# Biases as two-row products on TensorE: the expert phase's second bias moves from VectorE to TensorE, the gradient phase's from 128 rows to 2

## The chip, the cores and the metric

The kernel runs on one core of one Trainium2 chip. The core has five engines with their own instruction queues, which wait for each other by semaphores: TensorE (PE in the profile: matmuls, with PEld its weight loads, which overlap them), VectorE (DVE), ScalarE (ACT), GpSimd (POOL) and SyncE (SP, which here only issues transfers). The metric is device time in microseconds (us), as the median of several executions. One execution was also profiled; its trace is what is read below.

## The reference, cut to what matters

A layer works on 8 x 1024 tokens of width 256. First a sliding-window attention block with a small memory network, which is updated by one step of gradient descent; then a top-2 mixture of 8 experts, of which each keeps at most 640 tokens per choice. All in float32.

```
def loss_fn(params):                       # gradient phase
    pred = silu(k_flat @ w1.T + b1) @ w2.T + b2
    return 0.5 * jnp.sum((pred - v_flat) ** 2)
...
for c in range(K):                         # expert phase, K = 2 choices, E = 8 experts
    hmid = jax.nn.relu(jnp.einsum('ecd,edf->ecf', xb, W1) + b1[:, None, :])
    yb = jnp.einsum('ecf,efd->ecd', hmid, W2) + b2[:, None, :]
    y = y + ytok * (prb * keep)[:, None]
```

The two biases that the change touches are `b1` of the gradient phase (1024 numbers, added to every row of the hidden layer) and `b2` of the expert phase (8 experts x 256 numbers, added to every row of an expert's output, which is then weighted by the token's probability).

## The kernel before

The program is four phases one after the other: attention (to 500 us of the span), gradient (to 1550 us), merge with routing (to 2133 us) and experts (to the end). Each phase has one instruction list per engine, in the order in which the code is written; no scheduler moves anything. Waits are on counted events: `x_done.at(i, b)` is the semaphore value that event `(i, b)` brings.

**Precision.** TensorE multiplies float32r operands. To keep float32 accuracy each operand is split into a high part and a rest, and a product is three matmuls (`matmul_split`, line 96): rest x high, high x rest, high x high, accumulated in one PSUM bank. ScalarE or VectorE makes the high part by a copy into float32r, VectorE the rest by a subtraction.

**Gradient phase.** 65 tiles of 128 rows are taken in pairs. `forward(p, b)` makes the hidden layer of a tile in two halves of 512 columns. Each half begins with a matmul of `ones` (128x128) with `b1_rows` (128 rows x 512 columns), line 909, which puts the bias into the bank: row 0 of `b1_rows` is the high part of the bias, row 1 its rest, and the other 126 rows are zero. Six matmuls of `matmul_split` follow. There are 130 halves. `b1_rows` and `ones` are made at the phase's start by six VectorE instructions (lines 1200 to 1211); the first matmul waits for the last of them.

**Expert phase.** 16 rounds, one per choice and expert. A round has 640 slots, as five blocks of 128 rows. On TensorE: `up` eight times (12 matmuls of 320 columns each), then `down` for the five blocks, each of 24 matmuls of 256 columns in two halves of 12, with the transposes of the next round's slots in between: down(0) first half, down(1) first half, eight transposes, down(0) second half, down(1) second half, two transposes, then down(2), down(3), down(4) whole. The five outputs share two PSUM banks in turn, so down(2) waits until VectorE has read output 0 (`y_made`).

On VectorE a round ends with: the rests of the next `w1` (line 2185), the rest of the next slots' first part (line 2208, which waits for ScalarE's copy of the eight transposes), `add_bias` (five instructions of line 2223: `rows += b2 * prob`, on the rows gathered from `out`), `weigh(0)` and `weigh(1)` (line 2230: `ys = ps_y * prob + rows`), the rest of the slots' last block, the slot numbers of the next round, and `weigh` 2 to 4. GpSimd gathers and scatters the rows by indirect transfers.

`b2` comes as a 128 x 2048 array, the same in all partitions (1 MB), in one transfer of line 2299.

Of the kernel before, what the change touches and what calls it, by code (L numbers as in the profile page):

```python
# [7 lines left out]
F32R = mybir.dt.float32r  # L8
# [5 lines left out]
P = 128  # L14
B, S, D = 8, 1024, 256
HID = 1024
# [775 lines left out]
def gradient_phase(nc, io, sems, shared, halves, g1, g2, b1n, b2n, first_xT, b1_in, chunk_in):  # L792
    with ExitStack() as ctx:
        made = []

        def sb(name, shape, dt=F32):
            return ctx.enter_context(nc.sbuf_tensor(name, shape, dt))
# [16 lines left out]
        w2_v = io["w2"].rearrange("(c p) n -> p c n", p=P)  # L814

        ident, row_scale, b2c = sb("g_ident", [P, P]), sb("mem_row_scale", [P, P]), sb("b2_col", [P, KC])
        b1 = shared.xT[1]
        b1_rows, ones = sb("b1_rows", [P, HID], F32R), sb("g_ones", [P, P], F32R)
        dz_sum = sb("dz_sum", [P, HID])
        db2 = sb("db2_parts", [P, KC, PAIRS])  # L820
        rates, b1c = sb("g_rates_sb", [P, 4]), sb("b1_col", [P, HC])
# [286 lines left out]
        def vector(e):  # L1108
# [89 lines left out]
                e.tensor_tensor(dst, bank("g1", p, t)[:], dst, ALU.add).then_inc(*g1_added(p, t))  # L1198

            dve.wait_ge(*b1_in.at(0))  # L1200
            e.memset(rest[0][:, 0:P], 1.0).then_inc(*bias_made(0))
            e.tensor_copy(b1_rows[:], b1[:]).then_inc(*bias_made(1))
            dve.wait_ge(*bias_made.at(0))
            e.tensor_copy(ones[:], rest[0][:, 0:P]).then_inc(*bias_made(2))
            dve.wait_ge(*bias_made.at(2))
            e.tensor_tensor(rest[0][:], b1[:], b1_rows[:], ALU.subtract).then_inc(*bias_made(3))
            dve.wait_ge(*bias_made.at(3))
            dve.wait_ge(*ident_in.at(0))
            e.tensor_scalar(rest[0][:], rest[0][:], ident[:, 1:2], None, ALU.mult).then_inc(*bias_made(4))
            dve.wait_ge(*bias_made.at(4))  # L1210
            e.scalar_tensor_tensor(b1_rows[:], b1_rows[:], ident[:, 0:1], rest[0][:], ALU.mult, ALU.add).then_inc(*bias_made(5))
            rest_xT(0)
            for p in range(PAIRS + 1):
                now, both, back = p < PAIRS, p < NPAIR, p >= 1
# [801 lines left out]
def expert_phase(nc, io, sems, shared, s1, s2, w1_in, w2_in):  # L2016
    with ExitStack() as ctx:
        made = []

        def sb(name, shape, dt=F32):  # L2020
            return ctx.enter_context(nc.sbuf_tensor(name, shape, dt))
# [4 lines left out]
        def signal(name, events, step=1, new=False):  # L2026
            made.append(Signal(sems, name, events, step, new))
            return made[-1]

        ident, b1 = sb("e_ident", [P, P]), sb("e_b1", [P, E, HC])  # L2030
        b2 = sb("e_b2", [P, E, D])
        w1h, w1l = shared.w1
        w2h, w2l = sb("e_w2_h", [P, HC, D], F32R), sb("e_w2_l", [P, HC, D], F32R)
        xs = [sb(f"slots{i}", [P, SB, ROW]) for i in range(2)]
# [23 lines left out]

        xT_done, up_done, y_done = signal("e_xT_done", halves_of), signal("up_done", ups), signal("e_y_done", rows_of)

        rows_made = signal("e_rows_made", rounds)
        empty_made, token_made, prob_made = (signal(n, rounds) for n in ("empty_made", "token_made", "prob_made"))
        w1_low, w2_low = signal("e_w1_low", halves_of), signal("e_w2_low", halves_of)
        xT_low, h_high, h_low = signal("e_xT_low", halves_of), signal("e_h_high", ups), signal("e_h_low", ups)
# [11 lines left out]
        def turn(i, b):  # L2076

            return ps_y[(SB * i + b) % 2][:, 0:D]

        def tensor(e):  # L2080
            pe = Engine(e)

            def transpose_slots(i, half):
                bs = chunks[half]
                n = len(bs)
                pe.wait_ge(*slots_in[i % 2].at(i))
                pe.wait_ge(*ident_in.at(0))
                pe.wait_ge(*(xT_low.at(i, 0) if half else xT_low.at(i - 1, 1)))
                for m in range(KC):
                    for a, b in enumerate(bs):  # L2090
                        x = e.transpose(ps_x[:, (m * n + a) * P:(m * n + a + 1) * P], xs[i % 2][:, b, m * P:(m + 1) * P], ident[:])
                x.then_inc(*xT_done(i, half))

            def up(i, t):
                mc, out = slice(t * P, (t + 1) * P), ps_z[t % 2]
                pe.wait_ge(*xT_low.at(i, 1))
                pe.wait_ge(*w1_low.at(i, KC - 1))
                pe.wait_ge(*h_full.at(*before(i, t, 2)))
                for s in range(2):
                    cols = slice(s * HALF, (s + 1) * HALF)  # L2100
                    x = matmul_split(e, out[:, s, 0:HALF], [(w1h[:, k, mc], w1l[:, k, mc]) for k in range(KC)],
                                     [(xh[:, k, cols], xl[:, k, cols]) for k in range(KC)])
                x.then_inc(*up_done(i, t))

            def down(i, b, half):
                rows_b, ks, out = slice(b * P, (b + 1) * P), range(4 * half, 4 * half + 4), turn(i, b)
                if half == 0:
                    n = SB * i + b - 2
                    pe.wait_ge(*y_made.at(n // SB, n % SB))
                pe.wait_ge(*h_low.at(i, ks[-1]))  # L2110
                pe.wait_ge(*w2_low.at(i, half))
                x = matmul_split(e, out, [(hh[:, k, rows_b], hl[:, k, rows_b]) for k in ks],
                                 [(w2h[:, k], w2l[:, k]) for k in ks], half == 0, half == 1)
                if half:
                    x.then_inc(*y_done(i, b))

            transpose_slots(0, 0)
            transpose_slots(0, 1)
            for i in rounds:
                for t in range(HC):  # L2120
                    up(i, t)
                down(i, 0, 0)
                down(i, 1, 0)
                if i + 1 < ROUNDS:
                    transpose_slots(i + 1, 0)
                down(i, 0, 1)
                down(i, 1, 1)
                if i + 1 < ROUNDS:
                    transpose_slots(i + 1, 1)
                for b in range(2, SB):  # L2130
                    down(i, b, 0)
                    down(i, b, 1)
# [46 lines left out]
        def vector(e):  # L2179
# [7 lines left out]
            def rest_w2(i, k):  # L2187
                r = slice(4 * k, 4 * k + 4)
                dve.wait_ge(*w2_high.at(i, k))
                e.tensor_tensor(w2l[:, r], s2[:, r], w2h[:, r], ALU.subtract).then_inc(*w2_low(i, k))  # L2190
# [24 lines left out]
                dve.wait_ge(*h_high.at(i, t))  # L2215
                e.tensor_tensor(hl[:, t], h[:], hh[:, t], ALU.subtract).then_inc(*h_low(i, t))

            def add_bias(i):
                dve.wait_ge(*rows_in.at(i, SB - 1))
                dve.wait_ge(*prob_made.at(i))  # L2220
                dve.wait_ge(*b2_in.at(0))
                for b in range(SB):
                    x = e.scalar_tensor_tensor(rows[:, b], b2[:, i % E], prob[i % 2][:, b:b + 1], rows[:, b], ALU.mult, ALU.add)  # L2223
                x.then_inc(*rows_made(i))

            def weigh(i, b):
                dve.wait_ge(*y_done.at(i, b))
                dve.wait_ge(*rows_made.at(i))
                dve.wait_ge(*rows_out.at(i - 1, SB - 1))
                e.scalar_tensor_tensor(ys[:, b], turn(i, b), prob[i % 2][:, b:b + 1], rows[:, b], ALU.mult, ALU.add).then_inc(*y_made(i, b))  # L2230

            rest_w1(0)
            rest_slots(0, 0)
# [4 lines left out]
            for i in rounds:  # L2238
                for t in range(HC):
                    up(i, t)  # L2240
                    if i and t in (1, 3):
                        rest_w2(i, t // 2)
                if i + 1 < ROUNDS:
                    rest_w1(i + 1)
                    rest_slots(i + 1, 0)
                add_bias(i)
                weigh(i, 0)
                weigh(i, 1)
                if i + 1 < ROUNDS:
                    rest_slots(i + 1, 1)  # L2250
                    slot_tokens(i + 1)
                for b in range(2, SB):
                    weigh(i, b)
# [105 lines left out]
def layouts(a):  # L2359

    t = np.ascontiguousarray
    io = {"x": a["L0_attn_x"].reshape(NT, D), "memp": np.zeros((P, D), np.float32)}
    io["memp"][P - NMEM:] = a["L0_attn_mem"]
    for k in ("wq", "wk", "wv", "wo", "w1", "w2", "lin1", "lin2"):
        io[k + "T"] = t(a["L0_attn_" + k].T)
    io["w2"], io["b1"] = a["L0_attn_w2"], t(np.broadcast_to(a["L0_attn_b1"], (P, HID)))
    io["b1c"] = t(a["L0_attn_b1"].reshape(HC, P).T)
    io["b2c"] = t(a["L0_attn_b2"].reshape(KC, P).T)
    io["rates"] = np.empty((P, 2), np.float32)
    io["rates"][:, 0], io["rates"][:, 1] = a["L0_attn_alpha"], a["L0_attn_theta"]  # L2370
    io["gateT"] = t(a["L0_ffn_gate_w"].T)
    io["gate_b"] = t(np.broadcast_to(a["L0_ffn_gate_b"], (P, E)))
    io["W1"], io["W2"] = a["L0_ffn_W1"], a["L0_ffn_W2"]
    io["eb1"] = t(a["L0_ffn_b1"].reshape(E, HC, P).transpose(2, 0, 1))
    io["eb2"] = t(np.broadcast_to(a["L0_ffn_b2"], (P, E, D)))
    io["ident"] = np.eye(P, dtype=np.float32)
    io["masks"] = window_masks()
    io["before"] = np.triu(np.ones((P, P), np.float32), 1)
    io["tokens"] = t(1 + np.arange(NT, dtype=np.float32).reshape(NBLK, P).T)
    io["experts"] = t(np.broadcast_to(np.arange(E, dtype=np.float32), (P, E)))  # L2380

    io["mem_scale"] = np.zeros((P, P), np.float32)
    io["mem_scale"][:, P - NMEM:] = B
    return io
# [13 lines left out]
```

## Time and profile before

| | |
|---|---|
| median of 3 executions | 2667.22 us (2662.25 to 2668.25) |
| the profiled execution | 2662.25 us, of which its span is 2660.5 us |
| instructions in the span | 41009 |
| TensorE busy | 2469.9 us, 93% |
| VectorE busy | 1817.0 us, 68% |
| GpSimd, ScalarE busy | 1332.6 us, 1213.9 us |
| mean granted TensorE clock | 0.976 |

Lines of the profile name an engine, the line of the code, the operation, and what it writes and reads (`out<-in`, buffer numbers left out). For matmuls the form begins with the array rows * columns that the operation uses (`128*128`), then partitions x elements of the output. All matmuls of `matmul_split` stand under line 102. Start times are in us from the span's start. A matmul's own duration holds its latency; what it costs in a stream is the distance from its start to the next one's. [...]

### The profile page before, as it was taken

To read this page: it belongs to the slowest core of one execution; us is meant where nothing else is said; L and a number is where in the kernel's file an instruction comes from. 1 tells how busy PE (TensorE), PEld (TensorE's weight loads), DVE (VectorE), ACT (ScalarE), POOL (GpSimd) and SP (SyncE) were. 2 spreads that over 40 slices of the span, in tenths; PEclk is the share of its full clock that TensorE was granted. 3 is DMA by queue.
4 is the path that set the end of the run, shared out by engine and by line. 5 is a ranking of instruction groups with operands and counts; after the bars stand their busy time and mean duration, and the time that the engine had idled before them with its cause. 6 is when DMAs were issued, how large, how long until landed. Compare 5 with 4: busy or idle time off the path is not lost. (4 is left out here: it accounts for less than half of the span.)

```text
span 2660.5 us, 41009 instructions
## 1 busy us (share of the span) xinstructions
PE 2469.9 (93%) x15764; PEld 2191.6 (82%) x15764; DVE 1817.0 (68%) x3855; ACT 1213.9 (46%) x2127; POOL 1332.6 (50%) x805
## 2 busy tenths in 40 slices
PE   7899998599999999999999979999999579999998
PEld 6788787488888998888889967777777479999998
DVE  6888887566667666666667566666666556666665
ACT  4777777433333333333333246656556233333332
POOL 2443433355566666556666525666666423333333
PEclk9999999899999999999999989999999789999999
DMA  3222211420000000100000132222222034334331
GB/s 126 70 72 82 79 61 63 167 103 27 29 25 24 25 25 25 33 27 26 25 25 21 35 100 82 92 95 92 86 79 62 19 131 134 126 132 134 125 125 56
DMA packets 135362, 190.39 MB, mean 72 GB/s; under 512 B 13378, under 2 KB 104039, under 8 KB 135040
## 3 DMA queue, kind: packets, MB, share of 16 engines
q1 hardware_dynamic: 121344, 157.34, 18.2%
q0 software_dynamic: 13824, 30.44, 3.5%
q8 instruction: 125, 2.05, 0.3%
q14 instruction: 69, 0.57, 0.1%
HBM read 123.20 MB, written 72.12 MB: 73 GB/s over the span
## 5 line engine op out<-in xcount | busy, mean ns | idle before, releaser
L651 POOL TENSOR_TENSOR prob<-prob,softmax_small 128x1024 f32<-128x1024 f32 x65 | 124.1, 1909 | 236.9 <-DVE softmax_small L574 236.9
L1925 POOL TENSOR_TENSOR m_hl<-m_hf,m_hh 128x512 fp32r<-128x512 f32 x112 | 168.5, 1516 | 146.1 <-ACT m_hh L1633 145.9
L2161 ACT ACTIVATE e_hf<-e_ps_z,e_b 128x640 f32<-128x640 f32 x128 | 101.8, 795 | 269.5 <-PE e_ps_z L102 269.1
L2271 POOL DMA_INDIRECT out<-e_ys,slot_token x80 | 79.0, 987 | 280.1 <-DVE e_ys L2230 267.6
L102 PE MATMUL e_ps_y<-e_w_h,e_hl 128*128 128x256 f32 x640 | 185.0, 289 | 28.2 <-DVE e_ys L2230 28.2
L102 PE MATMUL e_ps_y<-e_w_h,e_hh 128*128 128x256 f32 x640 | 182.0, 284 | 0.0
L102 PE MATMUL e_ps_y<-e_w_l,e_hh 128*128 128x256 f32 x640 | 182.0, 284 | 0.0
L1937 POOL DMA_INDIRECT xbuf_d<-xn,scatter_rows x128 | 150.2, 1173 | 45.3 <-issue 38.9
L102 PE MATMUL e_ps_z<-slotsT_h,w_l 128*128 128x320 f32 x512 | 159.7, 312 | 0.9 <-DVE slotsT_l L2208 0.9
L102 PE MATMUL e_ps_z<-slotsT_l,w_h 128*128 128x320 f32 x512 | 159.5, 311 | 0.0
L102 PE MATMUL e_ps_z<-slotsT_h,w_h 128*128 128x320 f32 x512 | 159.4, 311 | 0.0
L1299 POOL TENSOR_TENSOR h_l<-h_full,h_h 128x1024 fp32r<-128x1024 f32 x65 | 158.4, 2437 | 0.0
L102 PE MATMUL g_bank<-halves_h,w2T_l 128*128 128x256 f32 (+1 forms) x528 | 150.4, 285 | 8.4 <-DVE halves_l L1142 8.4
L102 PE MATMUL g_bank<-dpred_h,h_l 128*128 128x256 f32 x520 | 151.9, 292 | 0.0
L1051 ACT ACTIVATE dpredT_h<-dpredT 128x512 fp32r<-128x512 f32 (+1 forms) x33 | 20.7, 626 | 286.3 <-DVE dpredT L1152 276.1
L102 PE MATMUL g_bank<-halves_l,w2T_h 128*128 128x256 f32 (+1 forms) x528 | 150.4, 285 | 0.0
L102 PE MATMUL g_bank<-halves_h,w2T_h 128*128 128x256 f32 (+1 forms) x528 | 150.3, 285 | 0.0
L102 PEld LDWEIGHTS e_ps_y<-e_w_h,e_hl 128*128 128x128 f32 x640 | 123.8, 193 | 31.7 <-DVE e_ys L2230 31.7
L102 PE MATMUL g_bank<-dpred_h,h_h 128*128 128x256 f32 x520 | 146.7, 282 | 0.0
L102 PE MATMUL g_bank<-dpred_l,h_h 128*128 128x256 f32 x520 | 146.7, 282 | 0.0
L459 ACT ACTIVATE prob<-prob,softmax_small 128x256 f32<-128x256 f32 x260 | 128.9, 498 | 28.3 <-DVE softmax_small L569 27.9
L1297 POOL TENSOR_TENSOR shared_x<-shared_x,silu_rest 128x1024 f32<-128x1024 f32 x17 | 41.3, 2429 | 200.0 <-DVE silu_rest L1133 200.0
(291 smaller groups left out, 8972.1 us busy)
## 6 DMA issues: line engine op xcount, KB each, us to landing
shared_x<-in_x SPq DMA_DIRECT2D x32, 512.0 KB, 5.0
shared_xT<-xT_d SPq DMA_DIRECT2D x64, 256.0 KB, 4.6
new_w1T<-in_W SPq DMA_DIRECT2D x16, 1024.0 KB
new_w2T<-in_W SPq DMA_DIRECT2D x16, 1024.0 KB, 5.7
xbuf_d<-new_w1T SPq DMA_DIRECT2D x16, 650.0 KB, 8.4
slots<-xbuf_d SPq DMA_DIRECT2D x16, 650.0 KB, 6.3
xn_d<-xn SPq DMA_DIRECT2D x32, 256.0 KB, 2.5
xT_d<-shared_xT SPq DMA_DIRECT2D x32, 256.0 KB, 2.5
```

What stands on the lines that cost most here:

```text
L102: i = e.matmul(out, a, b, start=first and n == 0, stop=last and n == len(terms) - 1)
L459: i = e.activation(p[:, h], p[:, h], ACTF.Exp, bias=sm[:, 1, h:h + 1], scale=1.0 / DH ** 0.5, accum_out=sm[:, 2, h:h + 1])
L651: e.tensor_tensor(p[:], p[:], sm[:, 3].unsqueeze(2).broadcast_to([P, HEADS, 2 * P]), ALU.mult).then_inc(*prob_made(g))
L1051: e.activation(dTh[:, :, 0:N], dpf[:, :, 0:N], ACTF.Copy).then_inc(*dT_high(p))
L1297: e.tensor_tensor(t[:], t[:], rest[g % 2][:], ALU.mult).then_inc(*slope_made(g))
L1299: e.tensor_tensor(hl[g % 4][:], hf[g % 2][:], hh[g % 4][:], ALU.subtract).then_inc(*h_low(g))
L1925: e.tensor_tensor(hl[:, t], hf[(HC * C + t) % NZ][:], hh[:, t], ALU.subtract).then_inc(*h_low(C, t))
L1937: e.indirect_dma_start(io["xbuf_d"], bass.IndirectOffsetOnAxis(ap=sidx[C % 2][:, k, j:j + 1], axis=0), x2[C % 3][:, j], None, bounds_check ...
L2161: e.activation(hf[(HC * i + t) % NHF][:].rearrange("p (s n) -> p s n", s=2), ps_z[t % 2][:, :, 0:HALF], ACTF.Relu, bias=b1[:, i % E, t:t + ...
L2271: e.indirect_dma_start(io["out"], bass.IndirectOffsetOnAxis(ap=token[i % 2][:, b:b + 1], axis=0), ys[:, b], None, bounds_check=NT - 1, oob ...
```

## The change

The expert bias is added on TensorE. `b2` is loaded as 2 rows x 2048 columns, `bias_rows` turns it once, in round 0 after `up` 4, into a high row and a rest row, and each `down(i, b, 0)` begins with a matmul of `ones` (2 rows x 128) with the expert's 256 columns of `b2_rows`. `add_bias` is gone, with its event `rows_made`; `weigh` waits for the gathered rows and for `bias_made` itself. In the gradient phase `ones` and `b1_rows` have 2 rows in place of 128, so the 130 matmuls of line 909 contract over 2 rows; `b1` is still loaded with 128 rows, of which two are used.

[...]

```
         ident, row_scale, b2c = ...                       # gradient phase
-        b1 = shared.xT[1]
-        b1_rows, ones = sb("b1_rows", [P, HID], F32R), sb("g_ones", [P, P], F32R)
+        b1 = shared.xT[1][0:2]
+        b1_rows, ones = sb("b1_rows", [2, HID], F32R), sb("ones_rows", [2, P], F32R)
...
-            e.tensor_copy(b1_rows[:], b1[:]).then_inc(*bias_made(1))
+            e.tensor_copy(b1_rows[:], b1).then_inc(*bias_made(1))
...
-        b2 = sb("e_b2", [P, E, D])                        # expert phase
+        b2, b2_rows, ones = sb("e_b2", [2, E * D]), sb("e_b2_rows", [2, E * D], F32R), sb("e_ones", [2, P], F32R)
...
             def down(i, b, half):
                 if half == 0:
+                    pe.wait_ge(*bias_made.at(5))
                     n = SB * i + b - 2
                     pe.wait_ge(*y_made.at(n // SB, n % SB))
+                    e.matmul(out, ones[:], b2_rows[:, i % E * D:(i % E + 1) * D], start=True, stop=False)
                 pe.wait_ge(*h_low.at(i, ks[-1]))
                 pe.wait_ge(*w2_low.at(i, half))
-                                 [(w2h[:, k], w2l[:, k]) for k in ks], half == 0, half == 1)
+                                 [(w2h[:, k], w2l[:, k]) for k in ks], first=False, last=half == 1)
...
-            def add_bias(i):
+            def weigh(i, b):
+                dve.wait_ge(*y_done.at(i, b))
                 dve.wait_ge(*rows_in.at(i, SB - 1))
                 dve.wait_ge(*prob_made.at(i))
-                dve.wait_ge(*b2_in.at(0))
-                for b in range(SB):
-                    x = e.scalar_tensor_tensor(rows[:, b], b2[:, i % E], prob[i % 2][:, b:b + 1], rows[:, b], ALU.mult, ALU.add)
-                x.then_inc(*rows_made(i))
-
-            def weigh(i, b):
-                dve.wait_ge(*y_done.at(i, b))
-                dve.wait_ge(*rows_made.at(i))
+                dve.wait_ge(*bias_made.at(5))
                 dve.wait_ge(*rows_out.at(i - 1, SB - 1))
                 e.scalar_tensor_tensor(ys[:, b], turn(i, b), prob[i % 2][:, b:b + 1], rows[:, b], ALU.mult, ALU.add).then_inc(*y_made(i, b))
+
+            def bias_rows():
+                dve.wait_ge(*b2_in.at(0))
+                dve.wait_ge(*ident_in.at(0))
+                e.memset(ys[0:2, 0, 0:P], 1.0).then_inc(*bias_made(0))
...
+                e.tensor_copy(ones[:], ys[0:2, 0, 0:P]).then_inc(*bias_made(1))
+                e.tensor_copy(b2_rows[:], b2[:]).then_inc(*bias_made(2))
...
+                e.tensor_tensor(b2[:], b2[:], b2_rows[:], ALU.subtract).then_inc(*bias_made(3))
...
+                e.tensor_scalar(b2[:], b2[:], ident[0:2, 1:2], None, ALU.mult).then_inc(*bias_made(4))
...
+                e.scalar_tensor_tensor(b2_rows[:], b2_rows[:], ident[0:2, 0:1], b2[:], ALU.mult, ALU.add).then_inc(*bias_made(5))
...
                     up(i, t)
+                    if i == 0 and t == 4:
+                        bias_rows()
...
-                add_bias(i)
                 weigh(i, 0)
...
-    io["eb2"] = t(np.broadcast_to(a["L0_ffn_b2"], (P, E, D)))
+    io["eb2"] = t(np.broadcast_to(a["L0_ffn_b2"].reshape(1, E * D), (2, E * D)))
```

The other VectorE instructions of lines 1201 to 1211 take 2 rows in the same way.

TensorE in a round of the expert phase, from the end of down(1) to the start of down(2) (`e_ps_x` are the transposed slots, `e_ps_y` the output banks, `e_w_h`, `e_w_l` the parts of `w2`), before:

```order
L102 MATMUL e_ps_y<-e_w_l,e_hh 128x256
L102 MATMUL e_ps_y<-e_w_h,e_hh 128x256
L2091 MATMUL e_ps_x<-e_ident,slots 128x128 x2
L102 MATMUL e_ps_y<-e_w_h,e_hl 128x256
L102 MATMUL e_ps_y<-e_w_l,e_hh 128x256
L102 MATMUL e_ps_y<-e_w_h,e_hh 128x256
```

and now:

```order
L102 MATMUL e_ps_y<-e_w_l,e_hh 128x256
L102 MATMUL e_ps_y<-e_w_h,e_hh 128x256
L2091 MATMUL e_ps_x<-e_ident,slots 128x128 x2
L2111 MATMUL e_ps_y<-e_b_rows,e_ones 128x256
L102 MATMUL e_ps_y<-e_w_h,e_hl 128x256
L102 MATMUL e_ps_y<-e_w_l,e_hh 128x256
```

One matmul is new, at the head of each of the five blocks; here it is the one that waits for `y_made`.

VectorE at the end of round 0, before:

```order
L2185 TENSOR_TENSOR w_l<-new_w1T,w_h 128x1024 x2
L2208 TENSOR_TENSOR slotsT_l<-e_ps_x,slotsT_h 128x2x512
L2223 SCALAR_TENSOR_TENSOR token_rows<-e_b,slot_prob,token_rows 128x256 x5
L2230 SCALAR_TENSOR_TENSOR e_ys<-e_ps_y,slot_prob,token_rows 128x256 x2
L2208 TENSOR_TENSOR slotsT_l<-e_ps_x,slotsT_h 128x2x128
```

and now, from the fifth `up` of round 0 on (lines are those of the changed code; `e_b` is `b2`, `e_b_rows` its two-row form):

```order
L2218 TENSOR_TENSOR e_hl<-e_hf,e_hh 128x640
L2231 MEMSET e_ys 2x128
L2233 CAST e_ones<-e_ys 2x128
L2234 CAST e_b_rows<-e_b 2x2048
L2236 TENSOR_TENSOR e_b<-e_b,e_b_rows 2x2048
L2238 TENSOR_SCALAR e_b<-e_b,e_ident 2x2048
L2240 SCALAR_TENSOR_TENSOR e_b_rows<-e_b_rows,e_ident,e_b 2x2048
L2216 CAST e_hh<-e_hf 128x640
```

```order
L2187 TENSOR_TENSOR w_l<-new_w1T,w_h 128x1024 x2
L2210 TENSOR_TENSOR slotsT_l<-e_ps_x,slotsT_h 128x2x512
L2226 SCALAR_TENSOR_TENSOR e_ys<-e_ps_y,slot_prob,token_rows 128x256 x2
L2210 TENSOR_TENSOR slotsT_l<-e_ps_x,slotsT_h 128x2x128
L2198 TENSOR_SCALAR slot_empty<-slots 128x5
```

Six instructions stand in round 0 between the rests of `up` 4 and `up` 5, and the five of line 2223 are gone from ahead of `weigh` in every round.

## Rows read from the trace of the kernel before

**Rows 1.** Gradient phase: busy us of PE, PEld, DVE, ACT, POOL; PEclk, DMA share, GB/s.
```profile
560.00:1500.00 940.00, 940.00 (x5797) 841.26 (x5796) 631.88 (x961) 328.77 (x480) 586.46 (x243) 1.00 0.08 25
```

**Rows 2.** Groups of TensorE's instructions, gradient phase: busy us, mean ns, idle before.
```profile
L909 PE MATMUL g_bank<-b_rows,g_ones 128*128 128x512 f32 x130 | 51.9, 399 | 12.5 <-DVE b_rows L1211 12.5
```

**Rows 3.** TensorE in the attention phase, in order of time: start us, us, instruction.
```profile
303.31 0.40 PE L102 MATMUL ps_proj<-w_l,wk_h 128*128 128x512 f32 x1
303.55 0.39 PE L102 MATMUL ps_proj<-w_h,wk_h 128*128 128x512 f32 x1
303.86 0.39 PE L367 MATMUL ps_scores<-kh,ql 64*128 64x256 f32 x2
304.09 0.28 PE L367 MATMUL ps_scores<-kl,qh 64*128 64x256 f32 x2
304.20 0.28 PE L367 MATMUL ps_scores<-kh,qh 64*128 64x256 f32 x2
...
304.56 0.28 PE L367 MATMUL ps_scores<-kh,qh 64*128 64x256 f32 x2
304.76 0.50 PE L102 MATMUL ps_proj<-w_h,wq_l 128*128 128x512 f32 x1
305.10 0.40 PE L102 MATMUL ps_proj<-w_l,wq_h 128*128 128x512 f32 x1
```

**Rows 4.** Waits from 2134 us on: who waited for whom, us, times, longest.
```profile
PE e_ps_y L102 <- DVE e_ys L2230: 28.2, 15, 1.9
```

**Rows 5.** TensorE at the wait of round 3, in order of time.
```profile
2263.10 0.28 PE L102 MATMUL e_ps_y<-e_w_h,e_hh 128*128 128x256 f32 x1
2263.21 0.38 PE L2091 MATMUL e_ps_x<-e_ident,slots 128*128 128x128 f32 x2
2265.48 0.39 PE L102 MATMUL e_ps_y<-e_w_h,e_hl 128*128 128x256 f32 x1 [1.88 <-DVE e_ys L2230]
```

**Rows 6.** VectorE at the same place.
```profile
2261.64 1.22 DVE L2208 TENSOR_TENSOR slotsT_l<-e_ps_x,slotsT_h 128x1024 fp32r<-128x1024 f32 x1 [0.20 <-ACT slotsT_h L2155]
2262.79 2.06 DVE L2223 SCALAR_TENSOR_TENSOR token_rows<-e_b,slot_prob,token_rows 128x256 f32<-128x256 f32 x5
2264.94 0.88 DVE L2230 SCALAR_TENSOR_TENSOR e_ys<-e_ps_y,slot_prob,token_rows 128x256 f32<-128x256 f32 x2
```

**Rows 7.** TensorE's matmul behind the wait, rounds 0, 4 and 14.
```profile
2170.40 0.39 PE L102 MATMUL e_ps_y<-e_w_h,e_hl 128*128 128x256 f32 x1 [1.89 <-DVE e_ys L2230]
...
2298.46 0.39 PE L102 MATMUL e_ps_y<-e_w_h,e_hl 128*128 128x256 f32 x1 [1.88 <-DVE e_ys L2230]
...
2616.82 0.39 PE L102 MATMUL e_ps_y<-e_w_h,e_hl 128*128 128x256 f32 x1 [1.88 <-DVE e_ys L2230]
```

**Rows 8.** Stretches at the lower granted clock (columns of Rows 1): first and last.
```profile
2171.39:2174.81 3.42, 3.42 (x18) 3.42 (x18) 0.08 (x1) 0.00 (x0) 1.82 (x2) 0.50 0.56 197
...
2553.69:2557.10 3.41, 3.41 (x18) 3.41 (x17) 0.16 (x2) 0.00 (x0) 1.91 (x2) 0.50 0.57 200
```

**Rows 9.** TensorE in round 0: the first matmul of `down`.
```profile
2161.70 0.28 PE L102 MATMUL e_ps_y<-e_w_h,e_hl 128*128 128x256 f32 x1
```

**Rows 10.** VectorE in round 0: the rest of `up` 4.
```profile
2157.98 0.83 DVE L2216 TENSOR_TENSOR e_hl<-e_hf,e_hh 128x640 fp32r<-128x640 f32 x1
2159.21 0.50 DVE L2214 CAST e_hh<-e_hf 128x640 fp32r<-128x640 f32 x1 [0.41 <-ACT e_hf L2161]
```

**Rows 11.** VectorE at the gradient phase's start: the bias rows.
```profile
501.52 2.06 DVE L1202 CAST b_rows<-shared_xT 128x1024 fp32r<-128x1024 f32 x1
503.50 1.05 DVE L1204 CAST g_ones<-silu_rest 128x128 fp32r<-128x128 f32 x1
504.58 1.22 DVE L1206 TENSOR_TENSOR silu_rest<-shared_xT,b_rows 128x1024 f32<-128x1024 f32 x1
505.84 0.75 DVE L1209 TENSOR_SCALAR silu_rest<-silu_rest,g_ident 128x1024 f32<-128x1024 f32 x1
506.63 1.28 DVE L1211 SCALAR_TENSOR_TENSOR b_rows<-b_rows,g_ident,silu_rest 128x1024 fp32r<-128x1024 f32 x1
```

More of the change, by code:

```diff
@@ L1200, in vector @@
             dve.wait_ge(*b1_in.at(0))
-            e.memset(rest[0][:, 0:P], 1.0).then_inc(*bias_made(0))
-            e.tensor_copy(b1_rows[:], b1[:]).then_inc(*bias_made(1))
+            e.memset(rest[0][0:2, 0:P], 1.0).then_inc(*bias_made(0))
+            e.tensor_copy(b1_rows[:], b1).then_inc(*bias_made(1))
             dve.wait_ge(*bias_made.at(0))
-            e.tensor_copy(ones[:], rest[0][:, 0:P]).then_inc(*bias_made(2))
+            e.tensor_copy(ones[:], rest[0][0:2, 0:P]).then_inc(*bias_made(2))
             dve.wait_ge(*bias_made.at(2))
-            e.tensor_tensor(rest[0][:], b1[:], b1_rows[:], ALU.subtract).then_inc(*bias_made(3))
+            e.tensor_tensor(rest[0][0:2], b1, b1_rows[:], ALU.subtract).then_inc(*bias_made(3))
             dve.wait_ge(*bias_made.at(3))
             dve.wait_ge(*ident_in.at(0))
-            e.tensor_scalar(rest[0][:], rest[0][:], ident[:, 1:2], None, ALU.mult).then_inc(*bias_made(4))
+            e.tensor_scalar(rest[0][0:2], rest[0][0:2], ident[0:2, 1:2], None, ALU.mult).then_inc(*bias_made(4))
             dve.wait_ge(*bias_made.at(4))
-            e.scalar_tensor_tensor(b1_rows[:], b1_rows[:], ident[:, 0:1], rest[0][:], ALU.mult, ALU.add).then_inc(*bias_made(5))
+            e.scalar_tensor_tensor(b1_rows[:], b1_rows[:], ident[0:2, 0:1], rest[0][0:2], ALU.mult, ALU.add).then_inc(*bias_made(5))
             rest_xT(0)
@@ L2059, in expert_phase @@
         xT_done, up_done, y_done = signal("e_xT_done", halves_of), signal("up_done", ups), signal("e_y_done", rows_of)
-        rows_made = signal("e_rows_made", rounds)
+        bias_made = signal("e_bias_made", range(6))
         empty_made, token_made, prob_made = (signal(n, rounds) for n in ("empty_made", "token_made", "prob_made"))
@@ L2216, in up @@
                 e.tensor_tensor(hl[:, t], h[:], hh[:, t], ALU.subtract).then_inc(*h_low(i, t))
-            def add_bias(i):
+            def weigh(i, b):
+                dve.wait_ge(*y_done.at(i, b))
                 dve.wait_ge(*rows_in.at(i, SB - 1))
                 dve.wait_ge(*prob_made.at(i))
-                dve.wait_ge(*b2_in.at(0))
-                for b in range(SB):
-                    x = e.scalar_tensor_tensor(rows[:, b], b2[:, i % E], prob[i % 2][:, b:b + 1], rows[:, b], ALU.mult, ALU.add)
-                x.then_inc(*rows_made(i))
-            def weigh(i, b):
-                dve.wait_ge(*y_done.at(i, b))
-                dve.wait_ge(*rows_made.at(i))
+                dve.wait_ge(*bias_made.at(5))
                 dve.wait_ge(*rows_out.at(i - 1, SB - 1))
                 e.scalar_tensor_tensor(ys[:, b], turn(i, b), prob[i % 2][:, b:b + 1], rows[:, b], ALU.mult, ALU.add).then_inc(*y_made(i, b))
+            def bias_rows():
+                dve.wait_ge(*b2_in.at(0))
+                dve.wait_ge(*ident_in.at(0))
+                e.memset(ys[0:2, 0, 0:P], 1.0).then_inc(*bias_made(0))
+                dve.wait_ge(*bias_made.at(0))
+                e.tensor_copy(ones[:], ys[0:2, 0, 0:P]).then_inc(*bias_made(1))
+                e.tensor_copy(b2_rows[:], b2[:]).then_inc(*bias_made(2))
+                dve.wait_ge(*bias_made.at(2))
+                e.tensor_tensor(b2[:], b2[:], b2_rows[:], ALU.subtract).then_inc(*bias_made(3))
+                dve.wait_ge(*bias_made.at(3))
+                e.tensor_scalar(b2[:], b2[:], ident[0:2, 1:2], None, ALU.mult).then_inc(*bias_made(4))
+                dve.wait_ge(*bias_made.at(4))
+                e.scalar_tensor_tensor(b2_rows[:], b2_rows[:], ident[0:2, 0:1], b2[:], ALU.mult, ALU.add).then_inc(*bias_made(5))
             rest_w1(0)
```

## The prediction, on record before the changed kernel ran

> **What bounds the kernel now.** I read the page first, then busy time by stretch, then TensorE's waits, then the timelines around the places that the change touches. In the middle of the gradient phase TensorE is busy for all 940 of 940 us, with the granted clock at 1.00 [rows 1]; VectorE has 308 us idle there. Whatever is added to TensorE's stream in this phase is added to the time, and whatever VectorE saves is worth nothing. In the expert phase TensorE has one repeated wait: 15 times, 28.2 us in all, for VectorE's `e_ys` [rows 4]. It stands before down(2) of rounds 0 to 14. Round 3 shows its cause: VectorE ends the rest of the slots, then does the five instructions of `add_bias` in 2.06 us, and only then `weigh(0)`, which frees the bank [rows 6]; TensorE, done with its two transposes, idles for 1.88 us [rows 5]. So the change takes its work from the engine that ends this wait, and puts it on the engine that bounds both phases.
>
> **Part 1: a matmul over 2 rows in a stream of matmuls over 128.** No row of before shows one. [...] Four distances in one such passage are longer than their like [rows 3]. Into the smaller tile: 303.55 to 303.86 is 0.31 us, where 303.31 to 303.55 is 0.24, so +0.07. The first one in the new tile: 303.86 to 304.09 is 0.23, the next 0.11, so +0.12. Back to the full tile: 304.56 to 304.76 is 0.20 in place of 0.11, so +0.09. The first one there: 304.76 to 305.10 is 0.34 in place of 0.24, so +0.10. No wait is printed at any of them; I read it as the array running empty before a change of tile, twice, and then a weight load with no matmul over it, twice. One score group pays 0.38 us for going in and coming out. A single two-row matmul also goes in and comes out, so it pays 0.38 too: I take this, as the rows are of the same kind. The lower bound is 0 (fewer rows can't make a stream of the same columns shorter, as the distance of 0.11 with 64 rows and 256 columns is that of 128 rows [rows 3, 5]); the upper one is 0.6, if each change costs the 0.31 of the longest distance.
>
> [...]
>
> Gradient phase: 130 matmuls of this kind were there before, as full ones [rows 2], so each changes by the surcharge only: 130 x 0.38 = 49.4 us, all on the path, since nothing idles there [rows 1]. Their six VectorE instructions at the phase's start keep their columns and so their length (6.4 us [rows 11]): 0. Expert phase: 80 new matmuls of 256 columns, each its own 0.12 us plus 0.38, so 80 x 0.50 = 40.0 us. If no surcharge, 9.6 us.
>
> **Part 2: `add_bias` goes.** 80 VectorE instructions; on the path they matter through the wait alone. What is late next? Two of the new matmuls stand before the eight transposes, so these come 2 x 0.50 = 1.0 us later, and with them ScalarE's copy, for which VectorE's rest of the slots waits [rows 6]. It begins at 2262.64 on round 3's clock and ends about 2263.85; `weigh(0)` follows, ends about 2264.35. TensorE itself comes to the wait 1.0 us later, after its transposes of 2263.21 plus about 0.22, so at 2264.43. VectorE is ready about 0.1 us ahead. Both sides shift by the same amount, so this holds at any price of the new matmul. The 28.2 us go. The margin is thin: with 0.3 us of wait left in each, 4.5 us would stay, which I keep for the range.
>
> **Part 3: the clock.** [...] From the matmul behind the wait of round 0 to that of round 14 it is 446.42 us [rows 7]. Round 3 to 4 holds such a fall and takes 32.98 us [rows 5, 7]; with all five alike, the other nine take (446.42 - 164.90) / 9 = 31.28 us. A fall costs 1.70 us, five cost 8.5. Without the idle time I expect them gone: -8.5; kept in full it would be 0.
>
> **Part 4: round 0.** `bias_rows` stands on VectorE between the rests of `up` 4 and `up` 5. The rest of `up` 4 ends at 2158.81 [rows 10]. Of its six instructions three have double the columns of one in [rows 11]: the subtraction 2 x 1.22, the multiplication 2 x 0.75, the last 2 x 1.28. The copy into float32r took 2.06 for 1024 columns there, but 0.50 for 640 in this phase [rows 10]; the second is nearer in place, so 2048 columns take about 1.6. With the two short ones (0.4), 8.5 us, so 2167.3 (with the slow copies, 4.1 and 1.05, about 12 us). TensorE comes to its first `down` at 2161.70 [rows 9] and now has to wait for this: `up` 5 to 7 go on without it, since ScalarE needs rests only three back. Stall 5.6 us; behind it the clock most likely falls (1.7 us), and VectorE, with three more rests, `w1` and the slots still to do, is about 0.4 us late at down(2). Against a round without wait and fall, which parts 2 and 3 have assumed for round 0 too, +7.7 us. The transfer of `b2` shrinks from 1 MB to 16 KB; nothing waited for it: 0.
>
> **Sum.** 49.4 + 40.0 - 28.2 - 8.5 + 7.7 = +60.4 us. The profiled execution took 2662.25 us, which would become 2722.7; it is the fastest of the three shown, the median 2667.22 would become 2727.6. I forecast 2725 us, slower by 2.2%.
>
> **Rivals.** (1) The change of tile costs nothing in this place, so a two-row matmul goes like a full one: 9.6 - 28.2 - 8.5 + 7.7 = -19.4, so 2648 us, faster. For it: in attention several engines are busy and a wait might hide in these distances. Against it: the same four distances, with no releaser printed, behind the transitions of the score group. It decides from a surcharge of 0.09 us on (19.4 / 210): below, the kernel is faster. (2) Half the surcharge, 0.19 us, because the empty array and the bare weight load overlap when a single matmul stands in the tile: 24.7 + 24.8 - 29.0 = +20.5, so 2688 us. For it: each group pays in two pieces at each end, and I add all four. (3) Dearer: the emptying in a phase that ran at 1.00 lets the clock fall there too. With one fall of 1.7 us in every third of the 33 pairs, +19, so 2744 us; a surcharge near 0.5 gives the same. Against it: the gaps are about 0.2 us, where the falls seen follow 1.88 us of idle time. (4) The wait at down(2) stays because `weigh(0)` is held by something else, such as the gathered rows; the 28.2 and 8.5 remain, +97, so 2764 us. Against it: `add_bias` waited for the same rows, and stands behind the slots' rest with no idle time [rows 6].
>
> **Chances.** Forecast 0.62, rival 1 0.12, rival 2 0.13, rival 3 0.10, rival 4 0.03. What a measurement can tell from no change is about 0.2%, 5 us. Only a surcharge between 0.07 and 0.11 us gives that, 0.02, taken from rivals 1 and 2. So faster 0.11, same 0.02, slower 0.87. The range runs from 2680 us, which takes in rival 2, to 2750, which takes in rival 3 and the slow copies of round 0; the two ends leave out rival 1, rival 4 and a few hundredths more.
>
> **What would show it.** In the gradient phase: distances of about 0.31 us before and 0.34 us after each matmul of line 909, the phase longer by about 49 us, TensorE still busy throughout. In the expert phase: no wait of line 2111 on `e_ys` beyond a few tenths, at most one or two stretches at 0.50 after round 0, rounds of about 31.9 us where they took 31.3 or 33.0 (31.3 - 1.9 + 5 x 0.50), and one wait of 5 to 6 us for `b2_rows` in round 0. The forecast is wrong if the gradient phase keeps its length: then the surcharge isn't there, and the kernel is faster.

## The result and the profile after

The changed kernel takes 2727.96 us (median of 4 executions, 2727.01 to 2729.41), the kernel before on the same chip 2666.34 us (4 executions). The ratio is 1.0233, with a 95% interval of 1.0216 to 1.0251: slower by 61.6 us. The forecast was 2725 us. The profiled execution of the changed kernel took 2728.01 us, its span is 2726.2 us, so the two spans differ by 65.7 us, 4 us more than the medians; the profiled execution of before was the fastest of its four, and 4.35 us of the difference lie in the two phases that the change does not touch.

| phase (from its first matmul on) | before | after | difference | forecast |
|---|---|---|---|---|
| attention | 507.97 | 510.57 | +2.6 | 0 |
| gradient | 1036.59 | 1089.55 | +53.0 | +49.4 |
| merge and routing | 594.27 | 596.02 | +1.8 | 0 |
| experts | 521.62 | 530.08 | +8.5 | +11.0 |

The mean granted clock is 0.976 of the full one, as before. Busy time of the engines in the changed kernel, from its page: TensorE has 90.6 us more than before, VectorE 49.4 us less, and the time goes up with TensorE's.

```profile
PE 2560.5 (94%) x15844; PEld 2199.8 (81%) x15844; DVE 1767.6 (65%) x3781; ACT 1216.8 (45%) x2127; POOL 1331.0 (49%) x805
```

Busy time by stretch, changed kernel (the middle of the gradient phase, the stretch at 0.50 around the end of round 0's stall, and most of the expert phase; columns as in [rows 1]):

```profile
577.00:1560.00 983.00, 983.00 (x5756) 826.18 (x5755) 601.56 (x959) 331.30 (x479) 581.23 (x240) 1.00 0.08 23
2221.14:2227.97 6.83, 4.62 (x17) 3.95 (x18) 6.73 (x8) 0.43 (x1) 0.00 (x0) 0.50 0.01 2
2230.00:2720.00 490.00, 489.56 (x3557) 467.61 (x3556) 286.95 (x453) 171.47 (x208) 168.75 (x154) 1.00 0.36 120
```

The first row answers to [rows 1]: TensorE is still busy throughout at a clock of 1.00, so the 53 us are neither a wait nor a lower clock, which also rules out the falls of rival 3; the busy row hides them, since a matmul's record holds its latency (0.39 us of record at a distance of 0.23, in the rows below). The third says that behind round 0 there is no longer a stretch at 0.50, where [rows 8] had two of five.

Where the gradient phase loses its time stands in the distances. TensorE's matmuls, changed kernel, around one matmul of line 909 (start, duration, and so on):

```profile
903.87 0.39 PE L102 MATMUL g_bank<-dz_h,xn_h 128*128 128x512 f32 x1
904.18 0.49 PE L909 MATMUL g_bank<-b_rows,ones_rows 2*128 2x512 f32 x1
904.61 0.51 PE L102 MATMUL g_bank<-w_h,g_xTl 128*128 128x512 f32 x1
904.95 0.40 PE L102 MATMUL g_bank<-w_l,g_xTh 128*128 128x512 f32 x1
905.18 0.39 PE L102 MATMUL g_bank<-w_h,g_xTh 128*128 128x512 f32 x1
...
903.64 0.19 PEld L102 LDWEIGHTS g_bank<-dz_h,xn_h 128*128 128x128 f32 x1
904.18 0.18 PEld L909 LDWEIGHTS g_bank<-b_rows,ones_rows 2*128 2x128 f32 x1 [0.35 <-issue]
904.60 0.19 PEld L102 LDWEIGHTS g_bank<-w_h,g_xTl 128*128 128x128 f32 x1 [0.24 <-issue]
904.71 0.19 PEld L102 LDWEIGHTS g_bank<-w_l,g_xTh 128*128 128x128 f32 x1
904.95 0.19 PEld L102 LDWEIGHTS g_bank<-w_h,g_xTh 128*128 128x128 f32 x1
```

The traces print the array rows and columns in use ahead of each form, and a tile is here no more than this print: the full tile is `128*128`, a small one `2*128`, as here, or `64*128`, as for the attention scores [rows 3]. Full matmuls of 512 columns stand 0.23 us apart (904.95 to 905.18). Here three distances are longer: 0.31 before line 909, 0.43 behind it, and 0.34 behind the first full one; together 1.08 in place of 0.69, so 0.39 us. The weight loads show how. A load normally starts one matmul ahead (903.64 for the matmul of 903.87). The load of line 909 starts with its own matmul, 904.18, after 0.35 us in which nothing was loaded, and so does the first load in the full tile (904.60). So on the way into the small tile, and again on the way out, the weights are not loaded ahead while the matmul before runs. That the array runs empty there, as the prediction reads its four distances, no view shows.

In the expert phase, around the head of down(3) of round 3, and at the places that answer to [rows 7] (first and last):

```profile
2331.73 0.28 PE L102 MATMUL e_ps_y<-e_w_h,e_hh 128*128 128x256 f32 x1
2331.93 0.38 PE L2111 MATMUL e_ps_y<-e_b_rows,e_ones 2*128 2x256 f32 x1
2332.24 0.38 PE L102 MATMUL e_ps_y<-e_w_h,e_hl 128*128 128x256 f32 x1
2332.47 0.28 PE L102 MATMUL e_ps_y<-e_w_l,e_hh 128*128 128x256 f32 x1
2332.58 0.28 PE L102 MATMUL e_ps_y<-e_w_h,e_hh 128*128 128x256 f32 x1
...
2233.09 0.38 PE L2111 MATMUL e_ps_y<-e_b_rows,e_ones 2*128 2x256 f32 x1
...
2678.74 0.38 PE L2111 MATMUL e_ps_y<-e_b_rows,e_ones 2*128 2x256 f32 x1
```

The distances are 0.20, 0.31 and 0.23 where full ones have 0.12 each: 0.74 against 0.24 without the instruction, 0.50 us for one two-row matmul. None of the down(2) heads has a printed wait, where [rows 4] had 28.2 us, so rival 4 is out. From the one of round 0 to the one of round 14 it is 445.65 us; before it was 446.42. So over these 14 rounds the trade is even: 70 matmuls of 0.50 us took what the waits and the falls gave back. What the phase lost lies at its two ends.

Round 0 has the new wait, of 4.5 us. From the waits of TensorE, and VectorE's work ahead of it, changed kernel:

```profile
PE e_ps_y L2111 <- DVE e_b_rows L2240: 4.5, 1, 4.5
```

```profile
2216.09 1.21 DVE L2234 CAST e_b_rows<-e_b 2x2048 fp32r<-2x2048 f32 x1
2217.33 2.28 DVE L2236 TENSOR_TENSOR e_b<-e_b,e_b_rows 2x2048 f32<-2x2048 f32 x1
2219.64 1.27 DVE L2238 TENSOR_SCALAR e_b<-e_b,e_ident 2x2048 f32<-2x2048 f32 x1
2220.95 2.34 DVE L2240 SCALAR_TENSOR_TENSOR e_b_rows<-e_b_rows,e_ident,e_b 2x2048 fp32r<-2x2048 f32 x1
```

### The profile page after: what moved, and what is told of

Its sections match the earlier page's. It is cut to its first block and busy times, and to the rows that moved or that the text cites. A ratio compares the mean times of both kernels' runs of the same rounds, so it can differ in the third digit from the quotient of the medians.

```text
span 2726.2 us, 41096 instructions
## 1 busy us (share of the span) xinstructions
PE 2560.5 (94%) x15844; PEld 2199.8 (81%) x15844; DVE 1767.6 (65%) x3781; ACT 1216.8 (45%) x2127; POOL 1331.0 (49%) x805
## 5 line engine op out<-in xcount | busy, mean ns | idle before, releaser
L1297 POOL TENSOR_TENSOR silu_slope<-silu_slope,silu_rest 128x1024 f32<-128x1024 f32 x16 | 38.2, 2386 | 219.6 <-DVE silu_rest L1133 219.6
L459 ACT ACTIVATE prob<-prob,softmax_small 128x256 f32<-128x256 f32 x260 | 128.8, 498 | 25.1 <-DVE softmax_small L569 24.6
```

The lines of the kernel that those rows point to most:

```text
L459: i = e.activation(p[:, h], p[:, h], ACTF.Exp, bias=sm[:, 1, h:h + 1], scale=1.0 / DH ** 0.5, accum_out=sm[:, 2, h:h + 1])
L1297: e.tensor_tensor(t[:], t[:], rest[g % 2][:], ALU.mult).then_inc(*slope_made(g))
```

## The experiments

All are changes of the kernel before, and each time is the median of at least four executions beside the kernel before on the same chip.

**e1 and e2: one part at a time.** e1 is the gradient part of the diff alone, e2 the expert part alone.

> The kernel before with the gradient phase's part alone: 130 matmuls of line 909 over 2 rows in place of 128. Theory (each change of the array's tile is paid, 0.38 us a matmul): 130 x 0.38 = +49.4 us on the median of before, 2716 us. Rival (two-row matmuls cost like full ones and the loss came from elsewhere in the changed kernel): 2666 us, no change. The trace should show the phase about 50 us longer with TensorE busy throughout.

> The kernel before with the expert phase's part alone. Theory: 80 x 0.50 = +40.0, the wait gone -28.2, five clock falls gone -8.5, the new wait of round 0 about +6: together +9 to +11 us, 2676 us. Rival (no price for the tile): -20 us. Rival (the wait's time was not worth its length): +20 us or more.

e1 took 2721.36 us, 53.9 more than before (ratio 1.0200, 1.0183 to 1.0217); e2 2673.30 us, 5.8 more (1.0026, 1.0015 to 1.0038). They add up to 59.7, of the 61.6 of the whole change, so the two parts hardly touch each other. The gradient part, which takes no work off an engine that anything waits for, is nine tenths of the cost. e2 came out better than the 9 to 11 us expected, though the upper end of its interval (10 us) reaches into them.

**e3: the same matmuls in the full tile.** As e2, but `ones`, `b2` and `b2_rows` with all 128 partitions; `b2_rows` gets zeros from `ident` in the other rows by the same multiplication that makes the two rows. Against the changed kernel:

```
-        b2, b2_rows, ones = sb("e_b2", [2, E * D]), sb("e_b2_rows", [2, E * D], F32R), sb("e_ones", [2, P], F32R)
+        b2, b2_rows, ones = sb("e_b2", [P, E * D]), sb("e_b2_rows", [P, E * D], F32R), sb("e_ones", [P, P], F32R)
```

> The expert phase's change as made, but with ones and b2_rows of 128 rows (126 of them zero), and the gradient phase as before: no matmul outside the tile 128x128 is added. Theory: 80 x 0.12 = +9.6, -28.2, -8.5, round 0 about +6 (its VectorE work keeps its columns): -21 us, 2645 us. Rival (an added matmul at the head of a block costs 0.5 us whatever its rows): +9 to +11, as the expert part alone.

2643.66 us, 23.8 less than before (0.9910, 0.9894 to 0.9927), and 29.6 less than e2: for 80 matmuls that is 0.37 us each. TensorE's matmuls around a head, e3:

```profile
2232.99 0.28 PE L102 MATMUL e_ps_y<-e_w_h,e_hh 128*128 128x256 f32 x1
2233.11 0.28 PE L2111 MATMUL e_ps_y<-e_b_rows,e_ones 128*128 128x256 f32 x1
2233.23 0.28 PE L102 MATMUL e_ps_y<-e_w_h,e_hl 128*128 128x256 f32 x1
```

The distance is 0.12 on both sides. VectorE's and the transfer's part of e3 are those of e2 with 64 times the rows, and no cost of theirs shows (the stall of round 0 is 4.6 us in e3, 4.5 in e2). So the expert part would have been a gain, and its 2 rows in place of 128 alone made it a loss.

**e4 and e10: the wait removed without any matmul.** The bias stays on VectorE, but each block's instruction stands just ahead of its `weigh`, so that only one is in front of `weigh(0)` in place of five. e10 is the same kernel run again beside e9.

```
-            def add_bias(i):
+            def add_bias(i, b):
...
-                for b in range(SB):
-                    x = e.scalar_tensor_tensor(rows[:, b], ...)
-                x.then_inc(*rows_made(i))
+                e.scalar_tensor_tensor(rows[:, b], ...).then_inc(*rows_made(i, b))
...
+                add_bias(i, b)                          # first in weigh(i, b)
-                add_bias(i)
```

> The kernel before with add_bias split by block, each of its five instructions right ahead of the weigh that needs it; TensorE's list is that of before. Theory (the wait at down(2) is VectorE's four instructions too many): four of 0.41 us leave its path, so the wait falls from 1.88 to about 0.25 us, 15 times: -24.5 us; the clock falls go with it: -8.5 us; 2633 us. Rival (the clock falls have another cause): -24.5 alone, 2642 us, with five stretches at 0.50 left. Rival (something else is as late): less than -10.

2634.11 us, 33.4 less than before (0.9877, 0.9861 to 0.9894); e10 gave 33.8 less (0.9872). The wait in e4, and the expert phase by stretch:

```profile
PE e_ps_y L102 <- DVE e_ys L2229: 4.5, 15, 0.3
```

```profile
2160.00:2620.00 460.00, 455.53 (x3498) 451.96 (x3497) 324.42 (x539) 176.89 (x214) 166.84 (x152) 1.00 0.39 127
```

15 waits of 0.3 us are left in place of 15 of 1.9, and the clock stays at 1.00 through all of them. This tests parts 2 and 3 of the forecast without any new matmul: the wait was caused by the order on VectorE, and the falls by the wait. Kernels that keep the wait (15 times, 28.2 us) keep the falls: e1, e5, e6 and e7 have five or six stretches of 3.4 us at 0.50 each, partly in other rounds than before.

**e5 and e6: the price by rows.** These are e1 with 96 rows (e5) or 64 (e6) of `ones` and `b1_rows` in place of 2; the traces print `96*128` and `64*128` for line 909. That 96 rows go like the full tile was the author's assumption; no row of before has such a matmul. The expectations stand behind the diff, first that of e5, then that of e6. Against e1:

```
-        b1 = shared.xT[1][0:2]
+        b1 = shared.xT[1][0:96]                        # e6: 0:64; the other slices alike
```

> [...] Theory (the tile's change costs, not the number of rows): the same time as before, 2667 us, within 3. Rival (operands of fewer than 128 rows cost, whatever the tile): about +50, 2720 us.

> [...] Theory: +53 us as with 2 rows (130 x 0.41, the surcharge that the steady part of the two-row gradient phase shows), 2720 us. Rival (the price grows as rows fall): clearly less than +50.

e5: 2666.59 us, 0.8 more than before (1.0007, 0.9997 to 1.0016). e6: 2717.46 us, 51.7 more (1.0200, 1.0183 to 1.0217), which is what two rows cost (53.9) within the intervals. TensorE's matmuls and weight loads around line 909 in e5:

```profile
915.28 0.40 PE L102 MATMUL g_bank<-dz_h,xn_h 128*128 128x512 f32 x1
915.51 0.39 PE L909 MATMUL g_bank<-b_rows,ones_rows 96*128 96x512 f32 x1
915.75 0.39 PE L102 MATMUL g_bank<-w_h,g_xTl 128*128 128x512 f32 x1
...
915.28 0.19 PEld L909 LDWEIGHTS g_bank<-b_rows,ones_rows 96*128 96x128 f32 x1
```

The load stands one matmul ahead again, and the distances are 0.23 and 0.24. And line 909 in the three kernels (minimum, median and maximum duration in ns, then first and last start), e5, e6 and the changed kernel:

```profile
L909 PE MATMUL g_bank<-b_rows,ones_rows x130: 391/396/796, 510.0 to 1510.8; 96*128 96x512 f32 x130
```

```profile
L909 PE MATMUL g_bank<-b_rows,ones_rows x130: 491/498/792, 510.1 to 1561.6; 64*128 64x512 f32 x130
```

```profile
L909 PE MATMUL g_bank<-b_rows,ones_rows x130: 490/500/789, 510.6 to 1562.6; 2*128 2x512 f32 x130
```

The price is a step between 96 and 64 rows and nearly flat from there down to 2. From the 9th to the 129th matmul of line 909 the traces have, for each of the 120, 0.013 us more than before with 96 rows, 0.400 with 64 and 0.407 with 2. So it does not grow as the rows fall: 96 rows cost nearly what 128 do, and 64 what 2 do. Where between 96 and 64 the step lies, and what in the array changes there, these runs do not show. The record of one two-row matmul in this stream is 0.10 us longer than that of one over 96 rows (medians of 500 and 396 ns above), and by the distances it takes 0.39 to 0.41 us more than a full one, way in and out included.

**e7: once per matmul or once per stay?** As e1, but the two matmuls of line 909 of one `forward(p, b)` stand next to each other, ahead of both `matmul_split` groups, so there are 65 stays in the small tile in place of 130. (A stay is what TensorE does in one tile between a change into it and the change out of it.)

```
+                for i, hc in enumerate(cols):
+                    (the matmul of line 909, into the bank of this half)
                 for i, hc in enumerate(cols):
-                    (the matmul of line 909)
```

> Gradient phase with two-row matmuls, but the two of a tile of tokens stand one behind the other, ahead of the twelve of matmul_split: 65 stays in the small tile in place of 130. Theory (a stay costs, whatever is in it): 65 x 0.41 = +27 us, 2694 us. Rival (each two-row matmul costs): +53, 2720 us. Both matmuls now wait for their banks, which stand free in the steady part, so 0 from that.

2690.38 us, 24.6 more than before (1.0092, 1.0075 to 1.0109), where e1 had 53.9 more. Its matmuls around one pair (x2 stands for both):

```profile
923.66 0.39 PE L102 MATMUL g_bank<-dz_h,xn_h 128*128 128x512 f32 x1
923.98 0.73 PE L909 MATMUL g_bank<-b_rows,ones_rows 2*128 2x512 f32 x2
924.64 0.50 PE L102 MATMUL g_bank<-w_h,g_xTl 128*128 128x512 f32 x1
924.98 0.39 PE L102 MATMUL g_bank<-w_l,g_xTh 128*128 128x512 f32 x1
```

From 923.66 to 924.98 it is 1.32 us for what takes 4 x 0.23 = 0.92 in one tile: 0.40 for the stay, whether one matmul or two are in it; the second matmul of a pair adds what a full one does. The 9th and the 129th matmul of line 909, between which the clock is at 1.00, before, in the changed kernel and in e7:

```profile
569.92 0.39 PE L909 MATMUL g_bank<-b_rows,g_ones 128*128 128x512 f32 x1
1505.72 0.39 PE L909 MATMUL g_bank<-b_rows,g_ones 128*128 128x512 f32 x1
...
575.99 0.49 PE L909 MATMUL g_bank<-b_rows,ones_rows 2*128 2x512 f32 x1
1560.58 0.49 PE L909 MATMUL g_bank<-b_rows,ones_rows 2*128 2x512 f32 x1
...
571.90 0.49 PE L909 MATMUL g_bank<-b_rows,ones_rows 2*128 2x512 f32 x1
1532.10 0.49 PE L909 MATMUL g_bank<-b_rows,ones_rows 2*128 2x512 f32 x1
```

That is 935.80, 984.60 and 960.20 us: 48.8 / 120 = 0.407 us per stay, and 24.4 / 60 = 0.407. So rival 2, that a single matmul pays half, is out: it pays 0.407, and as much as a pair.

**e8: the stall of round 0.** As e3, but `bias_rows` makes only expert 0's 256 columns after `up` 4; the other 1792 columns are done in four steps, three of them ahead of `weigh` 2, 3 and 4 of round 0 and the last behind it, and rounds from 1 on wait for these. Against e3:

```
-                    pe.wait_ge(*bias_made.at(5))
+                    pe.wait_ge(*bias_made.at(5 if i == 0 else 9))
...
+                    if i == 0:
+                        bias_step(1, b - 2)            # ahead of weigh(0, b), b = 2 to 4
+                if i == 0:
+                    bias_step(1, 3)
```

> The expert phase's bias on TensorE with 128 rows, as in the full-tile run, but of bias_rows only expert 0's 256 columns are made in round 0 after up 4; the other 1792 columns in the gaps before weigh 2 to 4 of round 0 and behind it. Theory: the wait of 4.5 us and the clock fall around it go, about -6 us on the full-tile run's 2643.7, so 2638 us. Rival (that wait cost nothing further, since the phase's clock was low there anyway): -4.5 or less.

2636.34 us, 29.4 less than before (0.9889, 0.9872 to 0.9905), where e3 had 23.8 less: 5.6 us better, though each of the two differences is uncertain by 4 us. The traces are clearer: down(2) of round 0 comes 36.64 us after the phase's first matmul in e3 and 28.30 in e8. Of these 8.3 us, 1.4 were there before the first `down`, where the clock of the phase's start rose sooner in e8, so 7.0 are the stall and the fall, more than this test's rival has. e8 has no wait for `e_b_rows`; e3 has this one, as the changed kernel has:

```profile
PE e_ps_y L2111 <- DVE e_b_rows L2240: 4.6, 1, 4.6
```

**e9: the last tenths.** As e4, but block 0's bias instruction stands between the rests of the next `w1` and the rest of the next slots, so `weigh(0)` follows the latter at once. Against e4:

```
             def weigh(i, b):
-                add_bias(i, b)
+                if b:
+                    add_bias(i, b)
...
                     rest_w1(i + 1)
+                add_bias(i, 0)
+                if i + 1 < ROUNDS:
                     rest_slots(i + 1, 0)
```

> As the run with the bias per block, but block 0's instruction stands before the rest of the slots, where VectorE waits about 0.2 us for ScalarE. Theory: the wait at down(2), 0.30 us in each of 15 rounds there, falls to about 0.1, so -3 us against that run, 2631 us, the fastest of all. Rival (ScalarE's copy, and so the rest of the slots, comes no earlier than VectorE now): the same time as that run.

> The run with the bias per block once more, as the neighbour of the one above on the same chip: 2634 us, -33 on before.

2626.65 us, 39.5 less than before (0.9850, 0.9837 to 0.9863), and 5.7 less than e10 (2632.32 us) in the same comparison. It is the fastest of all: 1.5% below the kernel before, 3.7% below the changed one, with no expert matmul added and VectorE doing 80 bias instructions as before. The expert phase by stretch, and its down(2) heads of rounds 0 and 14:

```profile
2160.00:2620.00 460.00, 458.16 (x3540) 457.95 (x3538) 323.25 (x543) 176.06 (x213) 169.07 (x155) 1.00 0.39 128
```

```profile
2170.88 0.36 PE L102 MATMUL e_ps_y<-e_w_h,e_hl 128*128 128x256 f32 x1
...
2581.22 0.36 PE L102 MATMUL e_ps_y<-e_w_h,e_hl 128*128 128x256 f32 x1
```

410.34 us for 14 rounds, 29.31 each, with no printed wait there and no bias matmul: the yardstick for the others. The gain on e10 is about twice the 3 us expected, for the reason given in the last section.

## Why the prediction was right, and where its terms were off

**What bounds.** Right. The gradient phase took the surcharge in full, and VectorE's 49.4 us of saved work were worth only the wait that they had caused.

**The tile change in the gradient phase.** That going in and coming out is paid held (0.407 us for a stay, with one matmul in it or two, e7), the term was 3.6 us too small: the phase grew by 53.0, not 49.4. The step that was mis-sized is the surcharge, 0.38 where 0.407 was measured (130 x 0.027 = 3.5). Over the matmuls of line 909 from the 9th on, the three distances are 0.325, 0.425 and 0.341 us on average, against 0.233, 0.231 and 0.229 before: +0.09, +0.19 and +0.11, where the attention scores had given +0.07, 0.12 + 0.09 = +0.21, and +0.10. The pieces are off by +0.02, -0.02 and +0.01, and the last hundredth is spread over the distances around them. That the attention scores would carry over so closely was not certain: a row of [rows 3] with `x2` is two score matmuls that start 2 to 5 ns apart, so its distances of 0.11 are for two at once, which the prediction did not say; its lower bound of 0, which rests on these distances too, was not shown by them. These scores are printed `64*128`, and no row of before showed that `2*128` costs the same; e6 and the changed kernel do, with 0.400 and 0.407 us a stay. The time up to the 9th matmul, where TensorE runs partly at 0.50, is 61.95 us before, 65.41 in the changed kernel and 67.26 in e1, so this start alone differs between executions by 2 us.

**The matmuls in the expert phase.** Right: a round of the changed kernel is 445.65 / 14 = 31.83 us long, of e9 29.31, so 2.52 / 5 = 0.504 for one, against 0.50. In e3 the same heads are 418.83 us apart (29.92 a round), so a full-tile one costs (418.83 - 410.34) / 70 = 0.121, against 0.12.

**The wait at down(2).** Gone, as forecast, in all 15 rounds. It was worth somewhat more than printed (below): of the 14 rounds between the heads I expected 70 x 0.50 - 14 x 1.88 - 8.5 = +0.2 us, and it was -0.8.

**The clock.** Before, five stretches of 3.4 us at a granted clock of 0.50 begin 0.9 to 1.5 us behind the down(2) heads of rounds 0, 3, 6, 9 and 12 (the first and the last in [rows 8]). These rounds take 33.0 us, the nine others between the heads of rounds 0 and 14 31.3 on average, so 1.70 for a fall. The five falls went with the wait, in the changed kernel as in e3, e4, e8, e9 and e10, which have none between the head of round 0 and that of round 14. That 0.3 us of idle time does not bring them is shown by e4; why 1.88 us did so in only five of 15 rounds is open. Before the change, the 14 rounds took 36.1 us more than in e9: 14 waits of 1.88 are 26.3, five falls of 1.70 are 8.5, and 1.3 are left.

**Round 0.** Forecast +7.7 for stall, fall and lateness; the traces of e3 and e8 have it at 7.0 us. The pieces were off both ways. VectorE's six instructions took 7.5 us rather than 8.5 (the large copy 1.21, not 1.6, and 2.28, 1.27 and 2.34 where 2.4, 1.5 and 2.6 were taken), so the stall was 4.5 us and not 5.6. The fall was longer, 6.83 us at 0.50 where 3.4 was taken, but 2.2 us of it lie in the stall itself; TensorE was busy for 4.62 us in it and so lost 2.3, not 1.7. No wait at down(2) came behind it (0.4 forecast). From the phase's first matmul to down(2) of round 0 it became 36.95 us from 31.56, +5.4, where the steps gave 2 x 0.50 - 1.9 + 7.7 = +6.8; the shorter stall (-1.1), the longer fall (+0.6), no lateness (-0.4) and 0.3 us from a clock that rose 0.7 us sooner in the phase's start leave +5.6; the last 0.2 us are open. Behind down(2) of round 14, eight more matmuls and no wait: +3.8 us against 4.0.

**The sum.** By the traces, +53.0 and +8.5 where I had +49.4 and +11.0. The gradient term 3.6 too small and the expert phase 2.5 too large cancel in part, so the sum (60.4, measured 61.6 by the medians) is nearer than its terms, which is luck. Rival 1's number was near too: with no surcharge, in e3, the kernel is 23.8 us faster, where rival 1 had -19.4.

## What to carry to other kernels

When a product contracts over fewer rows than its neighbours, pad it with zeros to their rows: here that made a bias matmul of the expert phase cost 0.12 us in place of 0.50 (e3), while in the gradient phase 96, 64 or 2 rows made none shorter than 128 did. If the small tile is needed, put what runs in it together: two bias matmuls in one stay paid the same 0.4 us as one (0.407 each, e7 and the changed kernel), and so did the score group of [rows 3] (0.38). That group is also where the small tile pays. Its twelve matmuls go two at a time, six distances of 0.11 and one stay of 0.38, about 1.1 us, where twelve full-tile ones at 0.12 would take 1.4; both are estimates from these rows, and no run has padded scores. And before moving an operation to another engine to end a wait, look at what is queued behind it on its own: moving one of five bias instructions ahead of each `weigh`, in place of all five ahead of the first, gave 33.4 us, where the bias matmuls gave 23.8 with the full tile and 29.4 at best.

## What the runs showed of the hardware

A printed wait is less than what it costs, as the wait is counted from the modelled end of the last matmul, which lies behind the point at which the next one could have started: in e9 the transposes' record is 0.38 us long, and the next matmul starts 0.14 us after theirs. The transposes and the matmul behind them, e10:

```profile
2227.44 0.38 PE L2091 MATMUL e_ps_x<-e_ident,slots 128*128 128x128 f32 x2
2228.11 0.39 PE L102 MATMUL e_ps_y<-e_w_h,e_hl 128*128 128x256 f32 x1 [0.29 <-DVE e_ys L2229]
```

and e9, where no wait is printed:

```profile
2229.36 0.38 PE L2091 MATMUL e_ps_x<-e_ident,slots 128*128 128x128 f32 x2
2229.50 0.36 PE L102 MATMUL e_ps_y<-e_w_h,e_hl 128*128 128x256 f32 x1
```

The distance is 0.67 us against 0.14: 0.53 for a wait printed as 0.29. Over 14 rounds e10's heads are 417.06 us apart, e9's 410.34, which is 0.48 a round, and the medians gave 5.7 us for the 15 where the printed waits sum to 4.5. Before the change, [rows 5] has 2.27 us over the same place, 2.13 more than e9, with 1.88 printed; by the rounds, (36.1 - 8.5) / 14 = 1.97 for each wait, if a fall is taken at 1.70. So the printed wait misses 0.1 to 0.2 us by the rounds and about 0.25 at the place itself.

VectorE took the same time over 2 partitions as over 128, 1.21 and 1.22 us for the large copy. The 1.21 is line 2234 of the changed kernel above, the 1.22 that of e3:

```profile
2162.19 1.22 DVE L2234 CAST e_b_rows<-e_b 128x2048 fp32r<-128x2048 f32 x1
```

The three instructions behind it took 2.29, 1.29 and 2.35 us, against 2.28, 1.27 and 2.34.
